# Rounding and loading of the second batch's context moved one tile ahead, and one ScalarE step moved by one pair

## The diff under test

The load and rounding of batch 1's pair k + 1 stand where those of pair k stood: pair 0 is rounded before tile 0's residual, pair 1 after it, pairs 2 to 7 during tiles 1 to 6, and none during tile 7. The loop of VectorE covers tiles 1 to 4 and tiles 5 and 6 are written out. ScalarE rounds tile 1 after the widening of pair 5 and not of pair 4.

```diff
@@ -563,8 +563,8 @@
 
 
                 if more_ctx:
-                    load_ctx(1, t.t, 0)
-                    load_ctx(1, t.t, 1)
+                    load_ctx(1, t.t + 1, 0)
+                    load_ctx(1, t.t + 1, 1)
                 halves(t, more_x, at_once)
 
             def store_x1(t, h):
@@ -575,9 +575,11 @@
                 sp.wait_ge(lo_ready, (t.t + d) * 4 + 4)
                 sp.dma_start(xT_dram[t.t + (d + 1)], r_xT[:, :].bitcast(F32)).then_inc(xT_stored, 16)
 
+            load_ctx(1, 0, 0)
+            load_ctx(1, 0, 1)
             tile(Tile(0), more_ctx=True, at_once=True)
             walk(sp, lambda t: tile(t, more_ctx=True), 1, 6)
-            tile(Tile(7), more_ctx=True, at_once=True)
+            tile(Tile(7), at_once=True)
             tile(Tile(8), at_once=True)
 
             walk(sp, lambda t: tile(t), 9, 12)
@@ -829,7 +831,7 @@
                     if w % 4:
                         act.wait_ge(w0_built, w + 1)
                         nc.scalar.activation(w0[:, w, :, :], w_ps[w % 2], ACT.Copy).then_inc(w0_odd if w % 2 else w0_even, 1)
-                if k == 4:
+                if k == 5:
                     quantise(Tile(1))
             act.wait_ge(codes_stored, 16)
             act.wait_ge(cw_done, 1)
@@ -1299,10 +1301,12 @@
             widen(0, 7, 0)
             widen(0, 7, 1)
             dve.wait_ge(c8_ready, 2 * KP)
+            quantise_ctx(1, 0, 0)
+            quantise_ctx(1, 0, 1)
             for n in range(4):
                 residual(Tile(0), n)
-            quantise_ctx(1, 0, 0)
-            quantise_ctx(1, 0, 1)
+            quantise_ctx(1, 1, 0)
+            quantise_ctx(1, 1, 1)
 
             def tile(t, more_ctx=False, last=False):
                 before = Tile(t.t - 1, 0, 1 - t.odd)
@@ -1312,25 +1316,25 @@
                 drain_lo(before, 0)
                 drain_lo(before, 1)
                 if more_ctx:
-                    quantise_ctx(1, t.t, 0)
+                    quantise_ctx(1, t.t + 1, 0)
                 residual(t, 1)
                 drain_lo(before, 2)
                 drain_lo(before, 3)
                 if more_ctx:
-                    quantise_ctx(1, t.t, 1)
+                    quantise_ctx(1, t.t + 1, 1)
                 residual(t, 2)
                 keep_score(before)
                 residual(t, 3)
 
-            walk(dve, lambda t: tile(t, more_ctx=True), 1, 6)
+            walk(dve, lambda t: tile(t, more_ctx=True), 1, 4)
+            tile(Tile(5), more_ctx=True)
+            tile(Tile(6), more_ctx=True)
             bn1(Tile(8))
             widen(1, 0, 0)
             widen(1, 1, 0)
             drain_lo(Tile(6), 0)
             drain_lo(Tile(6), 1)
-            quantise_ctx(1, 7, 0)
             widen(1, 2, 0)
-            quantise_ctx(1, 7, 1)
             widen(1, 3, 0)
             drain_lo(Tile(6), 2)
             drain_lo(Tile(6), 3)
```

## What the kernel has to compute

```python
def fake_quant(x, scale, zp):
    q = jnp.clip(jnp.round(x / scale + zp), 0.0, 255.0)
    return (q - zp) * scale

x = x + matmul(fake_quant(layernorm(x), x1_scale, x1_zp),      # attention, per batch
               fake_quant(ctx_4096, x2_scale, x2_zp))
h = layernorm(x).reshape(-1, 2048)
dots = h @ expand(centroids, codebooks).T                      # row and column masks come from these
W = expand(codes, codebooks)
y = (h @ W.T + bias) * (qmask[:, None] & kmask[None, :])
out = x + y
```

## Baseline

| | before |
|---|---|
| median of 3 runs | 1008.46 us (1008.41 to 1008.68) |
| the profiled execution | 1007.67 us, span 1005.9 us |
| TensorE busy | 940.0 us, 93% of the span |
| VectorE busy | 665.1 us, 66% |
| ScalarE busy | 344.7 us, 34% |
| TensorE busy in 60 to 70, 70 to 80 us | 1.92, 8.98 us at a granted clock of 0.63, 0.52 |
| TensorE busy in 80 to 110 us | 25.8 of 30 us |
| TensorE busy in 110 to 200 us | 88.6 of 90 us |
| TensorE busy in 200 to 260 us | 52.7 of 60 us |
| load of half a pair of the context | 1024 KB, median 8.9 us from issue to landing |

### Profiler output for the unedited kernel

One profiled execution on the slowest core, in us unless ns is written; L12 is line 12 of the kernel. 1 busy time (PEld: TensorE's weight loads), 2 busy tenths in 40 slices (PEclk: granted clock), 3 DMA queues, 4 the chain that ended last, 5 costly groups with the idle time before them and its releaser, 6 DMA issues.

```text
span 1005.9 us, 13702 instructions
## 1 busy us (share of the span) xinstructions
PE 940.0 (93%) x5123; PEld 423.6 (42%) x5123; DVE 665.1 (66%) x1052; ACT 344.7 (34%) x430; POOL 55.4 (6%) x158
## 2 busy tenths in 40 slices
PE   0658999989999999999999999999999999999998
PEld 0214555544555544333333333334444444444443
DVE  5786778787666536468886546647577576674733
ACT  2874354584455422323332223333112131121200
POOL 0021111220101010000000000000000000000000
PEclk9979999999999999999999999999999999999999
DMA  8985888845566656666676575434436435455332
GB/s 231 411 337 171 308 316 294 313 147 190 188 209 224 226 187 212 177 202 183 207 216 185 181 248 168 129 141 132 168 110 204 162 110 167 133 182 175 97 99 79
DMA packets 67833, 196.58 MB, mean 195 GB/s; under 512 B 7712, under 2 KB 8992, under 8 KB 63392
## 3 DMA queue, kind: packets, MB, share of 16 engines
q1 hardware_dynamic: 67776, 195.81, 59.0%
HBM read 136.99 MB, written 58.79 MB: 195 GB/s over the span
## 4 chain that ended last, share of the span: by engine, by line
PE 75%; DVE 9%; DMA 8%; issue 3%; ACT 3%; SPq 1%; POOL 1%; DVEq 0%; ACTq 0%; POOLq 0%
PE ps L1156 57%; PE ps L988 9%; PE ps L1127 5%; DMA r_ctx<-in_ctx 4%; DVE r_mid L1212 2%; DVE r_big L1202 2%; ACT r_big L815 2%; DVE r_mid L1224 1%; DMA x2T_spill<-r_mid 1%; PE ps L972 1%; DVE stats L1215 1%; DMA r_x<-in_x 1%; DMA r_x<-in_L_ffn_codebooks 1%; DMA x_spill<-r_mid 1%; DMA r_ctx<-x2T_spill 1%
## 5 line engine op out<-in xcount | busy, mean ns | idle before, releaser
L988 PE MATMUL ps<-r_big,r_q1T 128*128 128x512 f16 x1024 | 237.6, 385 | 7.7 <-ACT r_big L815 7.3
L1156 PE MATMUL ps<-r_big,r_ctx 128*128 128x512 f16 x768 | 179.5, 380 | 0.9 <-DVE r_x L1468 0.9
L988 PEld LDWEIGHTS ps<-r_big,r_q1T 128*128 128x128 f16 x1024 | 98.5, 99 | 121.7 <-ACT r_big L815 11.2
L1156 PEld LDWEIGHTS ps<-r_big,r_ctx 128*128 128x128 f16 x768 | 68.7, 98 | 105.4 <-issue 31.7
L1156 PE MATMUL ps<-r_big,r_x 128*128 128x512 f16 x480 | 104.9, 379 | 0.8 <-issue 0.8
L1156 PE MATMUL ps<-r_big 128*128 128x512 f16 x480 | 104.9, 379 | 0.0
L1420 DVE TENSOR_TENSOR r_big<-ps,r_big 128x512 f16<-128x512 f32 x72 | 49.8, 692 | 75.1 <-ACT r_big L920 74.6
L1156 PE MATMUL ps<-w,r_ctx 128*128 128x512 f16 x384 | 87.0, 379 | 0.9 <-DMA r_ctx<-x2T_spill 0.9
L920 ACT ACTIVATE r_big<-ps 128x512 f16<-128x512 f32 x72 | 43.0, 597 | 126.5 <-PE ps L1127 126.4
L913 ACT ACTIVATE r_q1T<-ps 128x512 f32<-128x512 f32 x32 | 18.9, 592 | 169.7 <-PE ps L1156 169.7
L1156 PEld LDWEIGHTS ps<-r_big,r_x 128*128 128x128 f16 x480 | 46.9, 98 | 57.6 <-ACT ps L896 1.3
(11 more groups left out here) (158 smaller groups left out, 1095.9 us busy)
## 6 DMA issues: line engine op xcount, KB each, us to landing
r_ctx<-in_ctx SPq DMA_DIRECT2D x24, 1024.0 KB, 8.9
r_ctx<-x2T_spill SPq DMA_DIRECT2D x48, 512.0 KB, 4.3
r_x<-in_x SPq DMA_DIRECT2D x32, 512.0 KB, 4.4
x_spill<-r_mid SPq DMA_DIRECT2D x32, 512.0 KB, 5.1
x2T_spill<-r_mid SPq DMA_DIRECT2D x16, 1024.0 KB, 5.6
r_ctx<-x_spill SPq DMA_DIRECT2D x48, 256.0 KB, 3.9
out<-r_ctx SPq DMA_DIRECT2D x48, 256.0 KB, 3.6
r_mid<-codes_u SPq DMA_DIRECT2D x34, 256.0 KB, 4.7
```

Of the source, the lines that this page charges most:

```text
L988: return pe.matmul(ps[:, n, :], lhs[:, k, :, e], q2[:, k, e, n * NB:(n + 1) * NB], start=(k == 0 and e == 0), stop=(k == KP - 1 and e == 1))
L1156: mm = pe.matmul(ps[:, bank(n), :], x[k][:, v, :], w[:, k, u, :], start=(name == "P4" and k == 0 and i == 0), stop=(k == 7 and i == 2), sk ...
```

## Measured

Run time stayed within half a per cent, down by 0.33%.

The changed kernel takes 1005.49 us (median of 7 runs, 1004.65 to 1007.88) against 1008.68 us for the kernel before (7 runs): ratio 0.9967, 95% interval 0.9955 to 0.998, or 3.2 us faster. The forecast was 1002.3 us, 6.2 us faster than the 1008.46 us known then. In a second set of runs the kernel before takes 1008.57 us (30 runs) and the changed one 1005.26 us (12 runs): ratio 0.9974, interval 0.9956 to 0.9992.

A forecast was written before the change was run, and what follows sets the result against it. From about 110 us TensorE is almost never idle, so only stretches where it stands still can pay. Tile 0's end 3.7 us plus tile 7's 2.5 us: 6.2 us off 1008.46, so 1002.3 us, range 999.3 to 1005.3.

The forecast's parts named there:

- the first step: End of tile 0: two widenings of pair 5 fill ScalarE's 7.09 us gap; first residual near 76.5, not 80.20: 3.7 us.
- a little: 70 to 80 us stretch: TensorE's granted clock, 0.52 there, may add some gain beyond the 6.2 us; no size given.
- the next limit: End of tile 0: VectorE limits, pair 7's widening still ending at 73.83, two 1.34 us parts before the residual near 76.5.
- the 2.5 us of tile 7: Tile 7: VectorE's 2.6 us less rounding and one competing load fewer give back about 2.5 us of TensorE's waits.
- tiles 1 to 6 only shift: Tiles 1 to 6: each still rounds two parts per turn, load released at the same place in order; no size given.
- the way to a slower kernel: Tiles 1 and 2: context loads meet x and stores, tile 1's gaps outgrow tile 0's saving; about 1011 us; slower 0.04.

## Review

### Why the prediction was half right

**The main cause.** The gain is the ScalarE step's. With that step alone, rounding tile 1 one pair later and leaving the context as it was, the kernel took 1003.6 us against 1008.57 us, 5.0 us faster; with the context move alone it took 1009.26 us, no change (ratio 0.9999). Both together, the change as made, gave 3.2 us. The forecast was 6.2 us because it added 2.5 us for tile 7, where 0.25 us came.

**Right: the first step.** ScalarE stood idle for 7.09 us because the rounding of tile 1 waited for its statistics, with TensorE 5.46 us behind it. Putting two widenings in that gap was forecast to bring the first residual of tile 0 forward by 3.7 us. Measured from tile 1's statistics, that residual came 3.4 and 3.8 us sooner in two profiles (19.92 and 19.55 us against 23.34). The closeness is in part luck: in the profile of the kernel before, TensorE's products just ahead of the residual ran at a granted clock of 0.54 and took about 1.0 us longer than with the context move alone, where it was 0.79 (both between 75 and 80 us). There the stretch took 22.32 us, against which the gain would be 2.4 and 2.8 us. The forecast had put the clock at "a little" on top. The forecast took the durations from the trace, 3.9 us for two widenings. The Trainium skill (ScalarE: Activation LUTs, What ACT_TABLE_LOAD costs) gives about 1.99 us for an activation of 2048 columns whose bias is a 128 x 1 operand and some 0.09 us for one more such operand; the trace agrees, 1.995 us for a widening and 2.09 us for the rounding, whose scale is such an operand too.

**Not seen in it: the roundings that filled a wait became the limit.** The prediction named VectorE the next limit and counted the two roundings ahead of the residual in its forecast of 76.5 us for the residual's start, yet did not ask what the end of tile 0 would be without them. VectorE's idle time there, 6.37 us, was the wait for the products that the ScalarE step brings forward. With the ScalarE step alone only 0.57 us of it is left, and the residual starts 17.11 us after tile 1's statistics. In the changed kernel the two roundings, 2.74 us, stand there instead, TensorE waits 2.36 us for the residual behind them, and the stretch is 2.4 to 2.8 us longer. Each half of the change used up the same idle time.

**Wrong: the 2.5 us of tile 7.** The step that failed was the conclusion that, as VectorE had no idle time just before tile 7's residual, 2.6 us less work ahead of it would bring the residual, and TensorE, forward by about 2.5 us. From tile 6's normalising to tile 7's first residual the kernel before takes 14.69 us, the changed one 14.43 and 14.45 us: where the roundings had stood, VectorE waits 2.31 us for ScalarE's high halves. Another chain ended at almost the same moment. The load of tile 8's x is issued when tile 6's residual has freed its buffer; VectorE's statistics wait 3.75 us for it (3.83 us before), ScalarE's rounding of tile 8 follows, and TensorE waits 1.6 us for that rounding before and after alike. In the kernel before it reads (VectorE, ScalarE, TensorE):

```profile
197.56 1.29 DVE L1185 BATCH_NORM_STATS2 stats<-r_x 128x6 f32<-128x512 f32 x2 [3.83 <-DMA r_x<-in_x]
...
202.86 2.09 ACT L785 ACTIVATE q<-r_x,sv 128x2048 uint8<-128x2048 f32 x1 [2.03 <-POOL sv L740]
...
205.01 0.62 PE L963 MATMUL ps<-id,q 128*128 128x128 f16 x8 [1.62 <-ACT q L785]
```

The waits from which the 2.5 us were taken, 4.1 us for the low halves and 1.5 us for the normalised rows, are totals over tiles 7 to 9. In tile 7 itself, 190 to 210 us, TensorE's waits in the kernel before were these:

```profile
PE ps L963 <- ACT q L785: 1.6, 1, 1.6
PE ps L972 <- DVE r_mid L1224: 0.5, 1, 0.5
PE ps L988 <- DVE r_mid L1212: 0.3, 1, 0.3
```

The low halves were 0.5 us there; the rest came while tiles 8 and 9 ran, and stayed almost the same. The prediction had also counted on the load of tile 8's x being rid of the context load beside it, and it landed hardly sooner: 5.8 us from the issue of its second half to the statistics, 5.9 us before. When the second half of tile 8's x was loaded some 6 us earlier, and the first 0.8 us earlier, into the buffer that the context had left free, the 1.6 us fell to 0.34 us and the stretch to 12.44 us, which shows what had held tile 7.

**Mis-sized: tiles 1 to 6 only shift.** From tile 0's first residual to tile 6's normalising the changed kernel takes 114.58 and 114.38 us against 113.79 us, 0.6 to 0.8 us more. By tile 1's second residual it is 0.3 and 0.5 us. In the first profile the second of the two roundings behind tile 0's residual waits 1.52 us for its context load, a wait that the kernel before does not have there; tile 2's statistics then wait 1.18 us for x, less than the 1.52 us before. The prediction had named this crowding of loads as the way to a slower kernel; it cost less than a microsecond. With the context move alone, where the residual comes later, that rounding did not wait and the stretch took 113.31 us; this fits the crowding, but no run shows it to be the whole cause.

So the sum was 3.4 to 3.8 at tile 0, 0.6 to 0.8 lost up to tile 6, and 0.25 at tile 7: 2.9 to 3.4 us in the two traces, against 3.2 us between the medians.

### What to carry to other kernels

Idle time on one engine that ends with another engine's work is free only as long as that work stays late: before filling a wait, and speeding up what ends it in the same change, work out how much of the wait is left, and try each half alone. An engine that shows no idle time ahead of a step is not yet the limit of it: follow the other inputs of the next step and see how many tenths of a microsecond later they come. Work moved to the same place one turn earlier changes above all the first and the last turn, and those are the ones to cost; the turns between, in which the engines do as much as before, lost only 0.6 to 0.8 us together here. The Trainium skill (Perfetto Trace Analysis, Optimization Strategy) puts the search as finding the gaps on the engine that one optimises and the instruction that updates the semaphore they wait for; in tile 7 the gap to look at was TensorE's 1.6 us for the rounded tile 8, which no part of the change touched.

### What the runs showed of the hardware that was not expected

GpSimd's five small steps between tile 1's statistics and its rounding, on 128 x 1 and 128 x 2 elements, take 6.25 us from 60.17 to 66.42, and the same five for tile 2 only 1.73 us. The timeline of the changed kernel:

```profile
60.00 2.53 DVE L1204 TENSOR_SCALAR r_big<-r_mid,sv 128x2048 uint8<-128x2048 f32 x2
60.17 1.16 POOL L733 TENSOR_TENSOR sv<-sv 128x1 f32<-128x1 f32 x1 [44.65 <-DVE sv L1191]
...
61.41 1.83 POOL L735 TENSOR_TENSOR sv<-sv 128x1 f32<-128x1 f32 x1
...
62.45 1.41 DVE L1293 TENSOR_SCALAR r_x<-r_big,sv 128x1024 f16<-128x1024 uint8 x2
...
63.78 2.60 DVE L1204 TENSOR_SCALAR r_big<-r_ctx,sv 128x2048 uint8<-128x2048 f32 x2
...
65.24 1.18 POOL L742 TENSOR_TENSOR sv<-sv 128x1 f32<-128x1 f32 x1
...
91.25 0.19 POOL L733 TENSOR_TENSOR sv<-sv 128x1 f32<-128x1 f32 x1 [5.68 <-DVE sv L1191]
91.53 0.55 POOL L735 TENSOR_TENSOR sv<-sv 128x1 f32<-128x1 f32 x1
```

The slow ones lie beside VectorE's roundings and one-hot comparisons and end within 0.1 us after one of these, the last at 66.42 beside 66.38 us; the fast ones lie where VectorE does other work or none. The Trainium skill (SBUF — State Buffer, Summary: rules for kernel authors) says that, when VectorE is in a two-port mode, whichever of it and GpSimd issues second is blocked until the first has finished. The trace is in line with that, but no run here took the VectorE work away, so the cause is not shown. The two durations differ by 4.5 us, and ScalarE's wait for these steps, which the change filled, was 7.09 us in the kernel before.

TensorE's granted clock fell to 0.91 between 240 and 260 us in the first profile of the changed kernel, with six products there in 2.44 us instead of 1.46, and was 1.00 there in its second profile, so one kernel shows both. It was 0.91 there in the profiles of the ScalarE step alone and of the context move alone too, and 1.00 in the one profile of the kernel before; why it falls in some executions stays open.
